# A dense mixture-of-experts layer replaced by one routed through DRAM

## The edit

The layer gets a function of its own. The routing is done for all tokens first. GpSimd then writes each token's row twice, once for each of its two experts, into a table in DRAM whose slots are sorted by expert, in 72 tiles of 256; each row carries the number of the place that its output goes to. Tiles are read back, turned, and multiplied with the weights of one expert, whose number is read into a register; each tile's output is scattered to a second table, from which the two rows of each token are read and weighed. The shared expert is computed for all tokens as before. Table slots that no token fills hold blank rows, written under an earlier stage.

The call, and the blank rows in feed_forward:

```diff
+            if blank_rows:
+                sp.dma_start(keep["moe_rows"].rearrange("(t p) c -> p t c", p=S),
+                             keep["blank"][:].unsqueeze(1).broadcast_to([S, 144, ROW])).then_inc(keep["blanked"], 16)
...
-                feed_forward(nc, d, keep, stage, "glu", 3, ACT.Silu, scale=1.0 / 127.0, ints=True)
+                feed_forward(nc, d, keep, stage, "glu", 3, ACT.Silu, scale=1.0 / 127.0, ints=True,
+                             blank_rows=True)
             elif stage == "l1_moe":
-                feed_forward(nc, d, keep, stage, "plain", 36, ACT.Gelu_apprx_tanh, bias=True, out_bias=True,
-                             experts=8, per_gate=4, gates=8, first_gated=4, gate_bias=True)
+                routed_feed_forward(nc, d, keep, stage)
```

The new function, cut to the transfers and the work on tiles. Ahead of what is shown, TensorE turns and routes all 16 groups and computes the shared expert, and VectorE finds each token's experts, gates and slots:

```diff
+def routed_feed_forward(nc, d, keep, tag):
+    G, X, C4, TS, NT, W = 4, 8, 4, 256, 72, ROW
+    T, groups = G * S, SEQS // G
+    x, ident = keep["x"], keep["ident"]
+    rows_d, back_d = keep["moe_rows"], keep["moe_back"]
...
+        @block.sync
+        def _(sp):
+            load_all(sp, loads, sem["weights"])
+            sp.wait_ge(sem["sent"], 16 * 2 * SEQS)
+            sp.wait_ge(sem["expert_ready"], 1)
+            for t in range(NT):
+                i = t % 4
+                if t >= 4:
+                    sp.wait_ge(sem["rows_turned"], t - 3)
+                    sp.wait_ge(sem[f"back{i}"], 32 * (t // 4))
+                sp.dma_start(rows[i][:], rows_d[TS * t:TS * t + TS].rearrange("(h p) c -> p h c", p=S))\
+                  .then_inc(sem[f"in{i}"], 16)
+                e = sp.value_load(expert[0:1, t:t + 1], min_val=0, max_val=X - 1)
+                reach(sp, sem["e_up"], C4 * (t - 2))
+                sp.dma_start(we[t % 3][:], d[tag + "_wu"][:, bass.ds(e * C4 + C4, C4), :]).then_inc(sem[f"we{t % 3}"], 16)
+            for i in range(4):
+                sp.wait_ge(sem[f"back{i}"], 32 * (NT // 4))
+            for g in range(groups):
+                i = g % 3
+                reach(sp, sem["r_ready"], g - 2)
+                for k in range(2):
+                    at = (k * SEQS + 4 * g) * S
+                    sp.dma_start(back[i][:, k], back_d[at:at + T].rearrange("(n s) c -> s n c", s=S))\
+                      .then_inc(sem[f"got{i}"], 16)
+        @block.gpsimd
+        def _(pool):
+            pool.wait_ge(keep["blanked"], 16)
+            pool.wait_ge(sem["placed"], 2)
+            pool.wait_ge(sem["staged_i"], 1)
+            for g in range(groups):
+                pool.wait_ge(sem["staged_x"], g + 1)
+                for s in range(G):
+                    n = 4 * g + s
+                    for k in range(2):
+                        pool.indirect_dma_start(rows_d, bass.IndirectOffsetOnAxis(ap=place[:, k, n:n + 1], axis=0),
+                                                staged[:, n, k, :], None).then_inc(sem["sent"], 16)
+            for t in range(NT):
+                i = t % 4
+                pool.wait_ge(sem[f"in{i}"], 16 * (t // 4 + 1))
+                pool.wait_ge(sem["ye_ready"], t + 1)
+                for k in range(2):
+                    at = rows[i][:, k, E:E + 1].bitcast(U32)
+                    pool.indirect_dma_start(back_d, bass.IndirectOffsetOnAxis(ap=at, axis=0), ye[i][:, k, :], None,
+                                            bounds_check=2 * SEQS * S - 1, oob_is_err=False).then_inc(sem[f"back{i}"], 16)
+            for g in range(groups):
+                pool.wait_ge(sem["var_ready"], g + 1)
+                pool.tensor_tensor(rstd[g % 3][:], rstd[g % 3][:], keep["minus_half"][:].broadcast_to([S, G]), ALU.pow)\
+                    .then_inc(sem["rstd_ready"], 1)
+        @block.tensor
...
+            def turn_rows(t):
+                pe.wait_ge(sem[f"in{t % 4}"], 16 * (t // 4 + 1))
+                reach(pe, sem["rowsT_ready"], t - 1)
+                for k in range(2):
+                    mm = pe.transpose(b[t % 2][:, S * k:S * k + S], rows[t % 4][:, k, 0:E], ident[:])
+                mm.then_inc(sem["rows_turned"], 1)
+            def expert_up(t):
+                pe.wait_ge(sem["rowsT_ready"], t + 1)
+                pe.wait_ge(sem[f"we{t % 3}"], 16 * (t // 3 + 1))
+                reach(pe, sem["e_act"], C4 * (t - 1))
+                for j in range(C4):
+                    mm = pe.matmul(b[2 + 2 * (t % 2) + j // 2][:, TS * (j % 2):TS * (j % 2) + TS],
+                                   we[t % 3][:, j, :], rowsT[t % 2][:], start=True, stop=True)
+                    mm.then_inc(sem["e_up"], 1)
+            def expert_down(t):
+                e = pe.value_load(expert[0:1, t:t + 1], min_val=0, max_val=X - 1)
+                pe.wait_ge(sem["e_act"], C4 * (t + 1))
+                reach(pe, sem["ye_ready"], t - 1)
+                for k in range(2):
+                    for j in range(C4):
+                        mm = pe.matmul(b[6 + t % 2][:, S * k:S * k + S], he[t % 2][:, j, S * k:S * k + S],
+                                       wd[:, bass.ds(e * C4 + (C4 + j), 1), :].rearrange("e a f -> e (a f)"),
+                                       start=j == 0, stop=j == C4 - 1)
+                mm.then_inc(sem["e_down"], 1)
+            turn_x(0)
+            for g in range(groups):
+                if g + 1 < groups:
+                    turn_x(g + 1)
+                route(g)
+            for g in range(groups):
+                for j in range(C4):
+                    up(g, j)
+                    if j > 0:
+                        down(g, j - 1)
+                    elif g > 0:
+                        down(g - 1, C4 - 1)
+                if g == 1:
+                    count_tokens()
+            down(groups - 1, C4 - 1)
+            pe.wait_ge(sem["added"], groups)
+            pe.wait_ge(sem["expert_ready"], 1)
+            turn_rows(0)
+            for t in range(NT):
+                if t + 1 < NT:
+                    turn_rows(t + 1)
+                expert_up(t)
+                if t > 0:
+                    expert_down(t - 1)
+            expert_down(NT - 1)
+        @block.scalar
...
+            def copy_rowsT(t):
+                act.wait_ge(sem["rows_turned"], t + 1)
+                reach(act, sem["e_up"], C4 * (t - 1))
+                act.activation(rowsT[t % 2][:], b[t % 2][:, 0:TS], ACT.Copy).then_inc(sem["rowsT_ready"], 1)
+            def expert_act(t):
+                e = act.value_load(expert[0:1, t:t + 1], min_val=0, max_val=X - 1)
+                reach(act, sem["e_down"], t - 1)
+                for j in range(C4):
+                    if j % 2 == 0:
+                        act.wait_ge(sem["e_up"], C4 * t + j + 2)
+                    act.activation(he[t % 2][:, j, :], b[2 + 2 * (t % 2) + j // 2][:, TS * (j % 2):TS * (j % 2) + TS],
+                                   ACT.Gelu_apprx_tanh, bias=ub[:, bass.ds(e * C4 + (C4 + j), 1)]).then_inc(sem["e_act"], 1)
+            act.wait_ge(sem["expert_ready"], 1)
+            copy_rowsT(0)
+            for t in range(NT):
+                if t + 1 < NT:
+                    copy_rowsT(t + 1)
+                expert_act(t)
+            for g in range(groups):
+                act.wait_ge(sem["shift_ready"], g + 1)
+                for s in range(G):
+                    i = act.activation(x[:, 4 * g + s, :], r[g % 3][:, s, :], ACT.Identity, bias=shift[g % 3][:, s:s + 1],
+                                       scale=rstd[g % 3][:, s:s + 1])
+                i.then_inc(sem["normed"], 1)
+        @block.vector
...
+            for k in range(2):
+                then(dve.tensor_tensor(pick[k][:], pick[k][:], slot_of[:].rearrange("s e n -> s n e"), ALU.mult))
+                then(dve.tensor_reduce(named[:], pick[k][:], AX.X, ALU.add))
+                dve.tensor_copy(place[:, k, :], named[:]).then_inc(sem["placed"], 1)
+                dve.wait_ge(sem["placed"], k + 1)
+            then(dve.tensor_tensor(passed_e[:], copy_bcast(tile_no[:], X), end[:].unsqueeze(1).broadcast_to([S, NT, X]),
+                                   ALU.is_ge))
+            then(dve.tensor_reduce(tile_no[:], passed_e[:], AX.X, ALU.add))
+            dve.tensor_scalar(expert[:], tile_no[:], float(X - 1), None, ALU.min).then_inc(sem["expert_ready"], 1)
+            def base(g):
+                dve.wait_ge(sem["staged_x"], g + 1)
+                dve.tensor_tensor(x[:, 4 * g:4 * g + 4, :], x[:, 4 * g:4 * g + 4, :],
+                                  ob[:].unsqueeze(1).broadcast_to([S, G, E]), ALU.add).then_inc(sem["based"], 1)
+                dve.wait_ge(sem["based"], g + 1)
+                dve.wait_ge(sem["down_done"], (g + 1) * C4)
+                dve.tensor_tensor(x[:, 4 * g:4 * g + 4, :], x[:, 4 * g:4 * g + 4, :],
+                                  b[g % 2][:].rearrange("s (n e) -> s n e", e=E), ALU.add).then_inc(sem["added"], 1)
+            for g in range(groups):
+                base(g)
+            dve.wait_ge(sem["expert_ready"], 1)
+            for t in range(NT):
+                i = t % 4
```

(243 more changed lines are left out.)

11 lines of the change are left out of this document (9 added, 2 removed).

## The program it belongs to

```python
def _moe_forward(x, Wfc_s, bfc_s, Wproj_s, bproj_s, Wr, Wfc, bfc, Wproj, bproj):
    ...
    shared = new_gelu(xf @ Wfc_s + bfc_s) @ Wproj_s + bproj_s
    logits = xf @ Wr
    probs = jax.nn.softmax(logits, axis=-1)
    topk_p, topk_i = jax.lax.top_k(probs, TOP_K)
    topk_p = topk_p / jnp.sum(topk_p, axis=-1, keepdims=True)
    gate = jnp.zeros((N, N_EXPERTS), dtype=xf.dtype)
    gate = gate.at[jnp.arange(N)[:, None], topk_i].add(topk_p)
    routed = jnp.zeros_like(xf)
    for e in range(N_EXPERTS):
        h = new_gelu(xf @ Wfc[e] + bfc[e]) @ Wproj[e] + bproj[e]
        routed = routed + h * gate[:, e:e + 1]
    return (shared + routed).reshape(Bb, Tt, C)
```

## The kernel as it stood

| what | us |
|---|---|
| median of three runs | 8150.24 |
| lowest and highest run | 8146.91, 8150.37 |
| the profiled execution's own time | 8146.42 |
| its span in the trace | 8144.6 |
| PE busy | 7059.7 (87%) |
| PE weight loads busy | 4422.9 (54%) |
| VectorE busy | 5466.4 (67%) |
| ScalarE busy | 4484.4 (55%) |
| GpSimd busy | 2975.7 (37%) |

### Its profile

The page is one execution under the profiler, slowest core; times in us unless marked ns, Lnnn a source line. Parts: engine busy times, 40 slices in busy tenths (PEclk is TensorE's granted clock), DMA queues, the critical chain, the costliest instruction groups (busy, mean ns, idle before and its releaser), DMA issues. The chain is left out here.

```text
span 8144.6 us, 178426 instructions
## 1 busy us (share of the span) xinstructions
PE 7059.7 (87%) x52336; PEld 4422.9 (54%) x52622; DVE 5466.4 (67%) x12831; ACT 4484.4 (55%) x15074; POOL 2975.7 (37%) x3693
## 2 busy tenths in 40 slices
PE   6998888899999888579996599989987888888895
PEld 5655555666666555346664366655543444444563
DVE  4875776544444477777773576657746888888687
ACT  3763665433333366457772366632225777787662
POOL 3663776300000188732223322230003333333465
PEclk7999998599999999889998799989999999999996
DMA  1000000000000000000000000000000000000000
GB/s 30 3 6 3 0 0 3 29 1 1 0 0 0 5 0 0 1 6 0 0 0 4 11 0 0 0 15 0 0 11 9 0 0 0 0 0 0 4 3 22
DMA packets 47577, 34.51 MB, mean 4 GB/s; under 512 B 26694, under 2 KB 42078, under 8 KB 46761
## 3 DMA queue, kind: packets, MB, share of 16 engines
q1 hardware_dynamic: 47401, 32.42, 1.4%
HBM read 28.20 MB, written 4.19 MB: 4 GB/s over the span
## 5 line engine op out<-in xcount | busy, mean ns | idle before, releaser
L1861 PEld LDWEIGHTS l_moe_y<-l_moe_wd,l_moe_hg 128*128 128x128 f32 x5888 | 728.3, 191 | 329.2 <-DVE l_moe_hg L2041 209.6
L1861 PE MATMUL l_moe_y<-l_moe_wd,l_moe_hg 128*128 128x128 f32 x5888 | 813.6, 281 | 25.5 <-DVE l_moe_hg L2041 23.8
L3321 ACT ACTIVATE l_attn_prob<-l_attn_score,l_attn_negmax 128x128 f32<-128x128 f32 x2048 | 730.8, 383 | 150.5 <-DVE l_attn_negmax L3448 150.2
L1834 PE MATMUL l_moe_u<-l_moe_xT,l_moe_wu 128*128 128x512 f32 x1472 | 759.2, 598 | 0.0
L1918 ACT ACTIVATE l_moe_h<-l_moe_u,l_moe_ub 128x512 f32<-128x512 f32 x576 | 393.9, 687 | 656.6 <-PE l_moe_u L1834 656.4
L2041 DVE TENSOR_TENSOR l_moe_hg<-l_moe_h,l_moe_g 128x512 f32<-128x512 f32 x512 | 352.2, 688 | 580.8 <-ACT l_moe_h L1918 575.0
L499 ACT ACTIVATE l2x_a_prob<-l2x_a_score,l2x_a_negmax 128x128 f32<-128x128 f32 (+1 forms) x2048 | 681.0, 352 | 81.0 <-DVE l2x_a_negmax L617 80.9
L1788 POOL TENSOR_TENSOR l_moe_rstd<-l_moe_rstd,keep_minus_half 128x4 f32<-128x4 f32 x32 | 35.8, 1119 | 1636.5 <-DVE l_moe_rstd L2066 1636.5
L3201 PE MATMUL l_attn_score<-l_attn_kd,l_attn_qk 128*128 128x512 f32 x1024 | 526.0, 595 | 0.0
L3321 ACT ACTIVATION_READ_ACCUMULATOR l_attn_prob<-l_attn_score,l_attn_negmax 128x1 f32 x2048 | 453.3, 221 | 0.0
L1477 ACT ACTIVATE l_attn_pT<-l_attn_turned 128x512 f32<-128x512 f32 x448 | 255.3, 625 | 342.0 <-PE l_attn_turned L1328 342.0
(11 more groups left out here) (477 smaller groups left out, 18377.3 us busy)
## 6 DMA issues: line engine op xcount, KB each, us to landing
out<-keep_x SPq DMA_DIRECT2D x1, 4096.0 KB, 15.9
l_xattn_kin<-in_ctxT SPq DMA_DIRECT2D x128, 19.2 KB, 1.9
l_moe_wu<-in_l_moe_wu SPq DMA_DIRECT2D x1, 2304.0 KB
l_moe_wd<-in_l_moe_wd SPq DMA_DIRECT2D x1, 2304.0 KB
l_xattn_cin<-in_ctxT SPq DMA_DIRECT2D x64, 19.2 KB, 2.0
l2x_ctx_c<-in_ctx SPq DMA_DIRECT2D x1, 1232.0 KB
l_compress_wck<-in_l_attn_wck SPq DMA_DIRECT2D x1, 1024.0 KB, 5.1
l_compress_wcv<-in_l_attn_wcv SPq DMA_DIRECT2D x1, 1024.0 KB, 7.1
```

The lines of the kernel that those rows point to most:

```text
L1834: pe.matmul(u_b[(p * J + j) % 2][:], wu[:, j, :], xT[p][:], start=True, stop=True).then_inc(sem["up_ready"], 1)
L1861: mm = pe.matmul(y_b[:, s, :], hg[(p * J + j) % 2][:, s * S:(s + 1) * S], wd[:, j, :], start=(j == 0 and s == 0 and not gate_bias), stop=( ...
L3321: i = act.activation(prob[b][:, j, :], score[b][:, j, :], ACT.Exp, bias=negmax[b][:, j:j + 1], accum_out=sums[p][:, b, 4 * j + c:4 * j + c ...
```

## Forecast, written ahead of the run

TensorE was taken to bound the old layer, about 1,190 us; the new one sums to 100 + 256 + 505 + 85 = 946 us, about 245 less. Predicted 7,900 us, range 7,700 to 8,130.

## On the chip

Faster: a run takes 5.4% less time than it did.

The changed kernel takes 7,706.82 us (median of four runs, 7,703.67 to 7,716.93) against 8,150.09 us before (four runs too, 8,146.91 to 8,150.37): a ratio of 0.9459, 95% interval 0.9443 to 0.9475, or 443 us less. The profiled execution has a span of 7,715.1 us, 429.5 less than that of before. These 421 us are the gain; the other 8 us lie in later stages, whose code is the same, and aren't explained; they are less than the 13 us between the runs of the changed kernel.

What follows compares the result with a forecast made beforehand.

Steps and rivals of the forecast that it cites:

- 72 tiles: Tile loop replacing 512 chunks: about 7 us a tile, (4.6 + 9.5)/2, so 505 us in all.
- weighing and norm: Behind the tiles: 16 groups at about 5 us, of VectorE operations of 0.28 and 0.34 us, 85 us.
- loads, turning, routing: Ahead of the tiles, at the start of the layer: about 100 us.
- 128 scatters into the sorted table: Ahead of the tiles, in a row on GpSimd: 256 us.
- 2 us for a scatter: Each indexed scatter on GpSimd, estimated from the 1.8 to 2.0 us a direct 32 to 64 KB transfer takes to land.
- two tiles per round trip: Tile loop: buffer refill waits for the output of four tiles before, so two tiles take one tile's PE work plus a trip.
- The rival, that the steps inside a tile set the pace: Tile loop, posed with the buffer experiments: more buffers change nothing, three stay within 1% of 7,707 us; no chance given.
- The trip: Add, two scatters, landing and reload in the tile loop: 0.7 + 2 x 2 + 2 + 2.5, about 9.5 us.
- TensorE's part: PE work per tile, by columns: 2.05 us up, 2.2 down, 0.3 for two transposes, 4.6 in all.
- The blank rows: Blank rows written under another stage: should cost nothing.
- The shared chunks: The 64 chunks kept, about 125 us, hide under the 128 scatters on GpSimd.
- The rival that would have been slower: Scatters take 4 us on GpSimd: tile 9.3 us, stage 1,370 us, kernel about 8,330; chance of slower 0.10.

## Afterwards

### Why the prediction was right, and by how much it was off

**The main cause.** The kernel is 443 us faster because TensorE no longer multiplies every token by every expert. The dense layer was bound by TensorE at the full clock: in 1,130 us inside it TensorE was busy for 1,096, VectorE for 478 and ScalarE for 445, and each of 576 chunks of 512 tokens took about 2 us. With 192 of them left (a shared and two routed experts, computed densely) the kernel took 7,407 us, 738 less than before. Routing keeps 64 shared chunks and 72 tiles, and gives some 300 of these 738 us back. 174 of them go to tiles that wait for their rows to go through DRAM: with six row buffers in place of four the kernel took 7,533 us. The other 126 were not taken apart. The trace has two stretches without a matmul that the dense layer, with its norm beside the matmuls, didn't have: 68 us in which TensorE waits for the rest of the 128 scatters and the first tile, and the 74 us of weighing and norm. The forecast said this direction, and had terms for all three. It named 7,900 us with a range of 7,700 to 8,130, so the 7,707 us measured lie only 7 us inside its lower end, and it is partly luck that they lie inside at all: the gain was forecast as 250 us and is 443.

**Where the sum was too large.** The layer was forecast term by term, and the trace of the changed kernel has each term:

| term | forecast, us | measured, us |
|---|---|---|
| loads, turning, routing | 100 | 82 |
| 128 scatters into the sorted table | 256 | 167 |
| 72 tiles | 505 | 460 |
| weighing and norm | 85 | 74 |
| the layer | 946 | 784 |

These 162 us are most of what the forecast gain lacked. Another 15 are the layer before, taken as 1,190 us and 1,205 in the trace; the rest lies in the 8 us of later stages and between the profiled executions and the medians.

**The term that was mis-sized: 2 us for a scatter.** No row of the trace before priced an indexed scatter, and the forecast took the time in which a direct transfer lands, 1.8 to 2.0 us, for the time that a scatter keeps GpSimd. These are two things. GpSimd is busy for 0.97 us and starts the next scatter 0.3 us later; the landing, 2.3 us after the issue, overlaps with the scatters that follow. With every scatter into the sorted table issued twice the kernel took 7,867 us, 160 more, which is 1.25 us for each of 128. The rate makes 89 of the 162 us by which the sum was too large. The price also stands twice in each tile's trip. With 1.3 us in place of 2 and the forecast's other numbers as they were, the trip is 0.7 + 2 x 1.3 + 2 + 2.5 = 7.8 us, a tile (4.6 + 7.8)/2 = 6.2 us, 72 of them 446 us, and the layer 100 + 167 + 446 + 85 = 798 us, against 784 measured. So this one price makes nearly all of the miss.

The Trainium skill, "DMA: Bandwidth & Descriptors", section "Anatomy of one DMA — SWDGE (gpsimd) path", puts the fixed cost of a transfer from GpSimd at about 2.0 us and says that completion makes most of it, not setup. The trace is near that sum, with 2.3 us to landing, and agrees less on the shares: the record on GpSimd is 0.97 us, two fifths of it. The Trainium skill, "Perfetto Trace Analysis", section "DMA Instruction — SWDGE (GPSIMD)", says that the recorded end of such an instruction is the end of its descriptors and not of the data. The trace agrees that it is not the end of the data, by the same two numbers; that it is the end of the descriptors no run here shows.

**The step that held: two tiles per round trip.** The forecast read from the code that a row buffer is refilled only when the output of four tiles before has landed, and that TensorE turns tile t+1 before it multiplies tile t, so that two tiles take one tile's matmuls plus a trip (add, two scatters, landing, reload). Measured, a tile took 6.2 us with four buffers; with three, where each tile waits for the one just multiplied, it took 13.3 us and the kernel 8,213 us; with six, 3.73 us and 7,533 us. With four buffers SP spent 323 us waiting for outputs to land before it could reload. The rival, that the steps inside a tile set the pace, would have left all three alike.

**Two sizes in that term were off, both on the high side.** The trip was forecast at about 9.5 us (its terms, 0.7 for the add, 4 for two scatters, 2 and 2.5 for two landings, add up to 9.2) and is 7.26 in the one followed here, from TensorE's end at 2,100.46 us: 0.14 until VectorE starts and 0.43 for its add, 0.83 until GpSimd starts, 1.29 from one scatter to the next, 2.32 until the reload is issued, 2.25 until TensorE has it. Nearly all of the difference is the scatter again: from the end of the add to the issue of the second scatter 2.1 us pass, where 4 were forecast. TensorE's part was forecast at 4.6 us a tile and is 3.73 at the full clock. That 4.6 was a sum of busy times of groups (1.03 us up and 1.09 us down for each chunk), but the records of neighbouring matmuls overlap in the trace. The rows before had a sign of it: the two groups add up to 577.3 + 613.7 = 1,191 us in a window of 1,130, in which TensorE was busy for 1,096. An up, a down and the next up of the kernel before (start, duration, engine, line, operation, count):

```profile
2001.91 1.02 PE L1834 MATMUL l_moe_u<-l_moe_xT,l_moe_wu 128*128 128x512 f32 x2
2002.77 1.05 PE L1861 MATMUL l_moe_y<-l_moe_wd,l_moe_hg 128*128 128x128 f32 x8
2003.66 1.02 PE L1834 MATMUL l_moe_u<-l_moe_xT,l_moe_wu 128*128 128x512 f32 x2
```

From up to up that is 1.75 us for both, and two chunks of 512 tokens, 3.5 us, plus the turning are the 3.73 us of a tile. The forecast's law (two tiles take one tile's matmuls and a trip) with the measured sizes still gives only (3.73 + 7.3)/2 = 5.5 us. More of the 6.2 us goes with the clock: in the tile loop, where TensorE was idle for 28% of the time, it was granted at 0.86 of full on average, and TensorE's records in the loop add up to 329.5/72 = 4.6 us a tile; with that the law gives 5.9 us. For the last 0.3 us, the trip followed here is one of the short ones. Of the 68 trips of the trace that refill a buffer, half take 7.3 us in the mean and the other half 8.8, most of it because the rows wait for TensorE, which is still at another tile. The mean of all, 8.0, gives 6.3 us. So the forecast's 4.6 us met the loop as it ran, but not for its reason.

**What cost nothing, as forecast.** The blank rows, 9,288 KB, landed in 62.3 us under the stage that writes them; the next stage's loads are issued at 744.77 us, before at 744.72. The shared chunks end under the scatters: TensorE finishes them at 1,780 us and then waits 68 us for the first tile, which has to wait for the last scatter.

**The rival that would have been slower** needed 4 us a scatter. That is three times the measured price, so it is ruled out for this kernel. (With 4 us in place of 2 the forecast's terms give about 9 us a tile, not the 9.3 that it named.)

### What to carry to other kernels

When transfers are issued one after the other by one engine, price each by how long it holds that engine; when something waits for a transfer's data, price it by its landing. Here these were 1.3 and 2.3 us. A ring of buffers that goes through DRAM has to be deep enough that the buffers less two, times the engine's pace, cover one tile's work plus the trip (less two, because the engine here turns one tile ahead of the one that it multiplies). One tile's work plus the trip is 3.73 + 7.3 = 11.0 us here; two tiles' time is 7.5 us and four tiles' 14.9, and four buffers gave 6.2 us a tile, six 3.73. Five weren't tried. To get an engine's pace from a trace, take the distance from one instruction to the same one a round later; the busy times of its groups overlap and add up to too much.

### What the runs showed of the hardware

- An indexed scatter of 128 rows of 512 or 516 bytes holds GpSimd for 0.96 to 0.98 us, with 0.30 to 0.33 us before the next, and lands in 2.3 us. How this depends on the number of rows wasn't tried.
- In the tile loop the granted clock was lower where TensorE waited more: 1.00 with six buffers (TensorE busy all the time), 0.86 with four (72% busy), 0.64 with three (47% busy). In 50 us without a matmul it was 0.50, the lower of its two levels. So a wait is paid twice: with three buffers TensorE's records of a tile add up to 6.4 us, against 3.73 us at the full clock. Being busy isn't the same as being at the full clock: in the routing of the changed kernel, after loads through which it was idle, TensorE was busy throughout this stretch at 0.50 (stretch, length, busy us and records of PE, PEld, DVE, ACT, POOL, then granted clock, DMA share, GB/s):

```profile
1630.00:1650.00 20.00, 20.00 (x99) 20.00 (x99) 2.96 (x5) 2.39 (x4) 0.00 (x0) 0.50 0.00 1
```

- Beside 138 to 141 GB/s of weights and rows in the loop with six buffers, TensorE was busy for all of 200 us, and a tile took 3.73 us. Two chunks take 3.5 us in the kernel before, with a DMA share of 0.00, and the turning 0.2, so no cost of the traffic shows there.
